# Two-layer mixture of experts with a recurrence between: the second layer's dispatch in two sets of tokens, its last block's shared expert in the slot loop

### Which function is being tuned?

```python
# x: (32, 128, 128); 4096 tokens of 128 numbers
x = x + _L0_ffn_ref(_L0_cond_ref(fside_BxS_0, cond_1024, x, coeffs), ...)   # 8 experts, top 2, gelu
x = x + _L1_ffn_ref(_L1_cond_ref(x, cond_1024, Wx, Wh, b), ...)

def _L1_cond_ref(x, h0, Wx, Wh, b):
    xp = jnp.einsum('ntd,dh->nth', x, Wx) + b
    def step(prev_h, xp_t):
        next_h = jnp.tanh(xp_t + prev_h @ Wh)
        return (next_h, next_h)
    _, h = jax.lax.scan(step, h0, jnp.swapaxes(xp, 0, 1))
    return jnp.swapaxes(h, 0, 1)

def _L1_ffn_ref(x, ln_scale, ln_bias, gate_w, Wg, Wu, Wd, sWg, sWu, sWd):
    xf = x.reshape(-1, H)
    xn = layernorm(xf) * ln_scale + ln_bias
    probs = softmax(xn @ gate_w.T)
    w = top-2 of probs, scaled to sum 1, as a row of 8
    out = _swiglu(xf, sWg, sWu, sWd)                       # the shared expert
    for e in range(8):
        out = out + w[:, e:e + 1] * _swiglu(xf, Wg[e], Wu[e], Wd[e])
    return out.reshape(B, S, H)
```

### Which lines change?

The tokens of layer 2 go to two sets of regions: blocks 0 to 5 with a table of 55 slots, blocks 6 and 7 with a table of 23. The first table is made during the last block of the recurrence, and its rows are loaded then, into buffers that lie in the raw expert weights instead of the recurrence's states. After the last step the loop begins with 4 slots of 128 tokens that do block 7's shared expert; the 78 expert slots follow. Block 7's router, positions, counts and the second table are spread over iterations of this loop by `POST_AT`; its 8 scatters go between the scatters of results (`SCATTER_AT`). The results of blocks 0 to 5 are read back after slot 55's results have landed, and blocks 0 to 2 are added and stored within the loop (`ADD_AT`). In the recurrence, the shared expert of blocks 0 to 6 is one plain float matmul per half of 256 columns instead of three on split operands, and ScalarE's copies of the state, the sum and the high part, and VectorE's low part, are gone. The slots' own expert matmuls stay split in three.

```diff
+SPLIT = 6
...
+PART_BLOCKS = (NB, SPLIT, NB - SPLIT)
+SLOTS = tuple(TOPK * n * BLK // P + E - 1 for n in PART_BLOCKS)
+SHARED_SLOTS = NT
+READ = 4
+WIDE = tuple(-(-n // READ) * READ for n in SLOTS)
+ROWS_AT_COL, PADS_AT_COL = WIDE, tuple(2 * n for n in WIDE)
+LAYER_SLOTS = SLOTS[0], SLOTS[1] + SLOTS[2]
...
-PAIR_AT, SILU_AT, DOWN_AT = ((4, 5), (8, 9)), (6, 10), ((10, 11), (14, 15))
...
+PAIR_AT, SILU_AT, DOWN_AT = (((3, 4), (7, 8)), ((9, 10), (11, 12))), (6, 11), ((12, 13), (15, 15))
...
-GAP_FILL, ROUTER_FILL = (14, 12, 10), 16
...
+GAP_FILL = 14, 12
...
+POST_AT = {"logits": 2, "one": 3, "two": 5, "gates": 8, "rows": 9, "ranks": 10, "ends": 13, "blocks": 14, "slots": 16}
+SCATTER_AT, PADS_AT, ADD_AT = range(6, 6 + 3 * NT * TOPK, 3), 32, (70, 73, 76)
...
+        slot_bufs = [list(carve(buf, (ROWS_RING, ROW), (2, HID), (2, HID), (2, HID))) for buf in (hT[:, BLK:], wgu)]
+        rows, silu_row, act_row, act_col = ([bufs[k] for bufs in slot_bufs] for k in range(4))
...
+            sp.wait_ge(wgu_split, E)
+            slot_rows(1, lambda: finish_regions(2))
+            slot_rows(2)
+            results_landed(1, SLOTS[1])
+            for n in range(SPLIT):
+                load_parts(n)
+            for n in range(len(ADD_AT)):
+                sp.wait_ge(summed, n + 1)
+                for q in range(4):
+                    sp.dma_start(y_quarters[q][:, n, :], base[q * B:(q + 1) * B, n, :]).then_inc(y_out, 16)
+            results_landed(1, LAYER_SLOTS[1])
+            for n in range(SPLIT, NB):
+                load_parts(n)
+            for n in range(len(ADD_AT), NB):
...
+            def scatter1(n, middle=lambda: None):
+
+                pool.wait_ge(b_free, b_use(n) + 1)
+                pool.wait_ge(pos_ready[1], n + 1)
+                pool.sem_inc(scatter_go, 1)
+                for t in range(NT):
                     if t == 1:
                         middle()
-                    paced = layer == 1 and n + 2 < NB
-                    if t == tiles_of[layer] - 1 and n == (NG, NB)[layer] - 1:
-                        pool.sem_inc(nearly_sent[layer], 1)
                     for k in range(TOPK):
-                        if paced:
-                            pool.wait_ge(h_done, STEPS * (n + 2) + 2 * (TOPK * t + k + 1))
-                        pool.indirect_dma_start(regions[layer], bass.IndirectOffsetOnAxis(ap=poss[layer][q][:, t, k:k + 1], axis=0),
-                                                hrows[layer][:, q, t, k, :], None).then_inc(scattered[layer][q], 16)
+                        i = TOPK * t + k
+                        if n + 2 < NB:
+                            pool.wait_ge(h_done, STEPS * (n + 2) + (2 * i + 2 if n < SPLIT - 1 else 3 * i // 2 + 2))
+                        send(1, n, t, k)
...
+            for n in range(NB - 1):
                 if n + 4 < NB:
                     add_one(n + 4)
-                scatter(1, n, n % 2, b_free, b_use(n) + 1, lambda: inv_std(n + 1) if n + 1 < NB else None)
-            scatter_results(1)
+                scatter1(n, lambda: inv_std(n + 1))
+            pool.wait_ge(b_free, b_use(NB - 1) + 1)
+            pool.wait_ge(pos_ready[1], NB)
+            pool.sem_inc(scatter_go, 1)
+            for r in range(LAYER_SLOTS[1]):
+                send_result(1, r)
+                if r in SCATTER_AT:
+                    send(1, NB - 1, *divmod(SCATTER_AT.index(r), TOPK))
...
-                        if s == STATE_AT:
-                            copy_state(i - 1)
-                        if s == CAST_AT:
-                            cast_state(i - 1, 1 - p)
...
+                if i == SPLIT + 1:
+                    find_blocks(1)
+                    make_table(1)
+                elif i >= 2:
+                    positions(1, i - 2, p)
                 if before:
                     variance1(i - 1, 1 - p)
-                    multiply(i - 1, 0)
                     logits1(i - 1)
                     choose(1, i - 1)
+                    multiply(i - 1, 0)
+                    gates(1, i - 1, 1 - p)
                     multiply(i - 1, 1)
-                    gates(1, i - 1, 1 - p)
-                if not ahead:
+                if i >= SPLIT:
                     positions(1, i - 1, 1 - p)
-                    split_state(i, p)
-
-            def last_block(n, p):
-
-                variance1(n, p)
-                logits1(n)
-                choose(1, n)
-                gates(1, n, p)
-                positions(1, n, p)
-                multiply(n, 0)
-                find_ends(1)
-                add_shared(n - 1, 1 - p)
-                make_table(1, lambda: multiply(n, 1))
-                add_shared(n, p)
...
+                if i == SPLIT:
+                    find_ends(1)
...
+            def add_shared_slot(q):
+
+                dve.wait_ge(result_ready[1], q + 1)
+                tile = base[:, NB - 1, q * P:(q + 1) * P]
+                dve.tensor_tensor(tile, result_ps[:, q % 2, 0:D], tile, ALU.add).then_inc(y_ready[1], 1)
+
+            def finish(q):
+                if q < SHARED_SLOTS:
+                    add_shared_slot(q)
+                else:
+                    gate_result(1, q - SHARED_SLOTS)
...
             def slots1():
-                lag = DOWN_LAG[1]
-                split_turned(0)
-                split_turned(1)
-                for j in range(SLOTS):
-                    multiply_slot(j)
-                    if j + 2 < SLOTS:
-                        split_turned(j + 2)
-                    if j >= lag:
-                        gate_result(1, j - lag)
-                for j in range(SLOTS - lag, SLOTS):
-                    gate_result(1, j)
+                lag, last = DOWN_LAG[1], NB - 1
+                add_shared(last - 1, (last - 1) % 2)
+                variance1(last, last % 2)
+                for q in range(SHARED_SLOTS + LAYER_SLOTS[1]):
+                    multiply_slot(q)
+                    r = q + 2 - SHARED_SLOTS
+                    if 0 <= r < LAYER_SLOTS[1]:
+                        split_turned(r)
+                    if q >= lag:
+                        finish(q - lag)
+                    if q == POST_AT["logits"]:
+                        logits1(last)
+                    if q == POST_AT["one"]:
+                        choose_one(1, last)
+                    if q == POST_AT["two"]:
+                        choose_two(1)
+                    if q == POST_AT["gates"]:
+                        gate_values(1, last)
+                    if q == POST_AT["rows"]:
+                        gate_rows(1, last, last % 2)
+                    if q == POST_AT["ranks"]:
+                        positions(1, last, last % 2)
+                    if q == POST_AT["ends"]:
+                        find_ends(2)
+                    if q == POST_AT["blocks"]:
+                        find_blocks(2)
+                    if q == POST_AT["slots"]:
+                        make_table(2)
+                    if q in ADD_AT:
+                        add_parts(ADD_AT.index(q))
+                for q in range(SHARED_SLOTS + LAYER_SLOTS[1] - lag, SHARED_SLOTS + LAYER_SLOTS[1]):
+                    finish(q)
...
+            def shared_gate_and_up(q):
+
+                if q >= 2:
+                    pe.wait_ge(slot_act[1], q - 1)
+                else:
+                    pe.wait_ge(prod_done, NC * (NB - 1))
+                mm(up_ps[:, q % 2, :], hT[:, hcols(NB - 1, q * P, P)], sw_raw[:, 0:2 * HID]).then_inc(up_ready[1], 1)
...
+            def slots1():
+
+                lag, last, count = DOWN_LAG[1], NB - 1, SHARED_SLOTS + LAYER_SLOTS[1]
+                experts = {}
+
+                def down(q):
+                    if q < SHARED_SLOTS:
+                        slot_down(1, q, sw_raw, 2 * HID)
+                    else:
+                        slot_down(1, q, wd, experts.pop(q - SHARED_SLOTS) * HID)
+
+                state_rows(last)
+                for q in range(count):
+                    r = q - SHARED_SLOTS
+                    if 0 <= r + 2 < LAYER_SLOTS[1]:
+                        turn_rows(1, r + 2)
+                    if r < 0:
+                        shared_gate_and_up(q)
+                    else:
+                        d, j = (1, r) if r < SLOTS[1] else (2, r - SLOTS[1])
+                        if j == 0:
+                            pe.wait_ge(table_ready[d], 1)
+                        if j % READ == 0:
+                            for k, e in enumerate(table_values(pe, d, j, READ, E - 1)[:SLOTS[d] - j]):
+                                experts[r + k] = e
+                        gate_and_up(q, experts[r])
+                    if q == 1:
+                        logits1(last, range(NT))
+                    if q == POST_AT["ranks"]:
+                        ranks(1, last)
+                    if q:
+                        turn_act(1, q - 1)
+                    if q >= lag:
+                        down(q - lag)
+                turn_act(1, count - 1)
```

(155 more changed lines are left out.)

449 lines of the change are left out of this document (202 added, 247 removed).

### What did one profiled run look like?

One profiled execution on the slowest core, in us unless ns is written; L12 is line 12 of the kernel. 1 busy time (PEld: TensorE's weight loads), 2 busy tenths in 40 slices (PEclk: granted clock), 3 DMA queues, 4 the chain that ended last, 5 costly groups with the idle time before them and its releaser, 6 DMA issues.

```text
span 503.3 us, 10089 instructions
## 1 busy us (share of the span) xinstructions
PE 406.7 (81%) x2457; PEld 337.9 (67%) x2457; DVE 323.5 (64%) x1223; ACT 220.4 (44%) x675; POOL 287.7 (57%) x298
## 2 busy tenths in 40 slices
PE   2979675423999999849999999997599999999900
PEld 1546545312999999736888888885468888888800
DVE  4898884720788888711577887775726666666626
ACT  2211206001777777604666555651035555555500
POOL 1327777772677777733146666666616666666610
PEclk9997695575999999959999899995889999999965
DMA  5992111213434342124401111111234333331168
GB/s 161 310 335 67 53 55 54 90 48 79 119 107 113 107 107 80 55 82 154 126 16 40 37 39 44 37 40 42 87 90 113 94 90 95 88 95 55 48 204 312
DMA packets 48620, 49.92 MB, mean 99 GB/s; under 512 B 8811, under 2 KB 37686, under 8 KB 48438
## 3 DMA queue, kind: packets, MB, share of 16 engines
q1 hardware_dynamic: 38710, 30.17, 21.6%
q0 software_dynamic: 8704, 17.97, 10.8%
q10 hardware_dynamic: 1152, 1.14, 0.6%
HBM read 28.00 MB, written 21.25 MB: 98 GB/s over the span
## 4 chain that ended last, share of the span: by engine, by line
PE 57%; POOL 15%; DVE 10%; DMA 8%; issue 7%; ACT 1%; SPq 1%; ACTq 1%; POOLq 0%; DVEq 0%
PE banks L1037 45%; POOL regions L416 12%; PE banks L1041 8%; PE banks L1103 3%; DMA parts<-results 2%; POOL results L433 2%; DMA regions<-parts,pos 1%; DMA regions<-first_w,pos 1%; DMA results<-stream,y_dest 1%; POOL rstd L421 1%; DMA hT<-regions 1%; DVE in_lo L884 1%; DVE parts L681 1%; SPq L379 1%; DMA xpow<-in_fside_BxS 1%
## 5 line engine op out<-in xcount | busy, mean ns | idle before, releaser
L433 POOL DMA_INDIRECT results<-stream,y_dest x144 | 138.0, 959 | 79.1 <-DVE stream L852 62.0
L416 POOL DMA_INDIRECT regions<-first_w,pos x64 | 62.1, 970 | 42.6 <-ACT hT L530 24.1
L416 POOL DMA_INDIRECT regions<-parts,pos x64 | 63.6, 994 | 34.6 <-issue 19.2
L514 ACT COPY hT<-banks 128x256 f32<-128x256 f32 x144 | 55.2, 383 | 3.4 <-PE banks L1041 3.1
L1041 PE MATMUL banks<-const_sb,hT 128*128 128x128 f32 x288 | 55.2, 273 | 0.1
L530 ACT ACTIVATE hT<-banks,pcol 128x32 f32<-128x32 f32 x128 | 36.8, 287 | 42.0 <-PE banks L1037 40.9
L948 DVE TENSOR_TENSOR hT<-hT,banks 128x256 f32<-128x256 f32 x72 | 30.4, 422 | 38.3 <-ACT hT L613 38.3
L1103 PE MATMUL banks<-const_sb,hT 128*128 128x128 f32 x144 | 40.5, 281 | 17.8 <-DMA hT<-regions 17.8
L1041 PEld LDWEIGHTS banks<-const_sb,hT 128*128 128x128 f32 x288 | 40.4, 141 | 17.3 <-DVE hT L948 0.6
L1037 PEld LDWEIGHTS banks<-hT,wh 128*128 128x128 f32 x256 | 41.5, 193 | 15.4 <-ACT hT L530 9.3
L1037 PE MATMUL banks<-hT,wh 128*128 128x32 f32 x256 | 49.3, 275 | 0.2 <-ACT hT L530 0.2
(11 more groups left out here) (154 smaller groups left out, 890.4 us busy)
## 6 DMA issues: line engine op xcount, KB each, us to landing
hT<-regions SPq DMA_DIRECT2D x144, 65.0 KB
parts<-results SPq DMA_DIRECT2D x16, 512.0 KB, 3.6
results<-stream,y_dest POOLq DMA_INDIRECT x144, 2.3
base<-in_x SPq DMA_DIRECT2D x12, 128.0 KB, 3.3
regions<-const_sb SPq DMA_DIRECT2D x18, 65.0 KB, 2.6
first_w<-in_L_ffn_W SPq DMA_DIRECT2D x1, 1024.0 KB, 7.6
first_w<-in_L_ffn_W SPq DMA_DIRECT2D x2, 512.0 KB, 9.5
first_w<-in_L_ffn_b SPq DMA_DIRECT2D x1, 1024.0 KB, 8.9
```

The source lines that it names most:

```text
L416: pool.indirect_dma_start(regions[layer], bass.IndirectOffsetOnAxis(ap=poss[layer][q][:, t, k:k + 1], axis=0), hrows[layer][:, q, t, k, :] ...
L433: pool.indirect_dma_start(results[layer], bass.IndirectOffsetOnAxis(ap=y_dest[:, s:s + 1], axis=0), y_row[:, s, :], None).then_inc(results ...
L514: nc.scalar.copy(act_col[:, j % 2, :], act_turned_ps[:, j % 2, 0:HID]).then_inc(act_copied[layer], 1)
```

### How fast was the old version?

| what | value |
|---|---|
| time, median of 3 runs | 503.94 us (503.25 to 504.46) |
| the profiled execution: its own time, its span | 505.51 us, 503.3 us |
| busy share of the span: TensorE, weight loads, VectorE, ScalarE, GpSimd | 81%, 67%, 64%, 44%, 57% |
| mean granted TensorE clock | 0.88 |
| share of the chain that ended last: TensorE, GpSimd, VectorE, DMA | 57%, 15%, 10%, 8% |

### Faster or slower?

Run time went up by 2.8%.

The changed kernel takes 517.75 us (median of 10 runs, 515.11 to 520.64), against 503.6 for the kernel before in the same comparison: a ratio of 1.028, with a 95% interval of 1.025 to 1.032. The forecast was 483. The profiled execution has a span of 514.3 us, 11.0 more than before.

What follows compares the result with a forecast made beforehand. It took three successive stages as the bound: the wait after the last tanh, slots at 1.46 us with TensorE busy, and the end. Its terms, -25 + 8.8 + 4 + 3 - 11 = -20 us, gave 483 us, range 474 to 493.

Steps and rivals of the forecast that it cites:

- The recurrence's own steps I take as unchanged, since tanh and its matmul set them: In the recurrence: the steps keep their length, because tanh and its matmul set them; no term in the sum.
- block 6's products behind the first table: In the last recurrent block: the first table delays block 6's products, an estimated 3 us added.
- From the last recurrent step to the first expert slot: After the recurrence: an earlier first table and four shared slots bring the first expert slot to about 346, 25 us earlier.
- At the end: After the last result sent: only two blocks are still loaded, 12.4 us instead of 23.5, so 11 us less.
- TensorE has little to do after the last tanh: Between last tanh and first expert matmul: router, counts, table and row loads take 32.4 us, TensorE having little to do.
- 6 more of them: In the slot loop: six more expert slots at 1.46 us each give back 8.8 us.
- The stalls of block 7's router between the slots: In the slot loop: block 7's router runs on VectorE between slots, stalls of an estimated 4 us.
- The rival that was named: In the slots: VectorE's chains and GpSimd's sends stretch 1.46 to 1.75 us, adding 23, for 506; same 0.02, slower 0.04.
- GpSimd was closer to the end than the sum had it: In the slot loop: GpSimd's 86 sends take 108 us, under the slots' 114, and should not set the end.

### Why was the prediction wrong?

**The main cause.** The changed kernel is slower because of the order in which the recurrence's side work is queued, and not because of the split dispatch. The change moved VectorE's first product of the shared expert from ahead of the router's logits to behind the router's choice, and ScalarE's copies of the rows from steps 3 and 4 (counted from 0) to 1 and 2. With both put back (the copies together with the logits' matmuls, which the change had moved one step earlier) and all else of the change kept, the kernel takes 493.5 us instead of 517.75: 24 us less, and 2.2% less than before the change. With the order of VectorE's products alone put back it takes 507.8. That new order put into the old kernel, by itself, made that 545.7 us, in a single run, instead of 504.9. Of the 30.1 us by which the recurrence grew, 5.0 are left when both orders are put back.

**The step that failed** was "The recurrence's own steps I take as unchanged, since tanh and its matmul set them". The prediction looked at what the steps do, and at whether the engines had time, and not at the order of the queues. It saw the delay only for block 6's products behind the first table, at 3 us. The recurrence went from 109.8 to 139.9 us. In blocks 2, 3, 5 and 6, and briefly in block 1, TensorE reaches a matmul of the shared expert that must wait for VectorE's product. In block 5 VectorE has the silu at 313.5 + 0.6 = 314.1 us, but stands at the router's logits until 315.87, waiting for GpSimd's `rstd` (the layer norm's inverse deviation), and then does the router's choice until the product at 318.93. TensorE idles 2.49 us, and the next recurrent matmul, which needs none of this, is queued behind. The Trainium skill, "TensorE: Matmul & The Clock Gate", section "Architectural detail: the array is 16× 32×32, not 1× 128×128", states that the queues of ScalarE and VectorE are strictly first in, first out; the trace agrees, with a product that could start at 314.1 left until 318.93. The wait could be read ahead of the run: the old trace had the logits at 319.42, 7.5 us into a block of 13.2, and the diff put the product behind them and the matmul that needs it at the 12th step.

**The clock took about as much again, by an estimate.** TensorE's idle before the product comes to 10.7 us in five waits. Against the kernel with both orders put back, the recurrence is 25.1 us longer (139.9 and 114.8), so some 14 us, an estimate, are steps at a low clock. In block 5, where the clock stayed at 1.00, the wait cost 16.5 - 14.1 = 2.4 us against the same block with both orders put back. Blocks 2, 3 and 6, where the clock went to 0.50 during the wait or right behind it, lost 4.1 to 5.7 us. After such a wait a step took 2.13 us where it takes 1.10 at full clock; with matmuls put into the wait, the chain still waited, but the steps right behind went back to 1.10, and the time fell from 517.75 to 512.5. The Trainium skill, the same page, section "HAM oscillation — how this bites in real kernels", describes waits that put TensorE back to half clock, so that each next piece of work starts slow. These runs agree, with steps of 2.13 and 1.10 us. That is not all of it: in blocks 4 and 7 no matmul waited for the product, and the clock went to 0.50 at 294 and 345 us while TensorE was busy. With both orders put back block 4 keeps its clock, and block 7 does not. What makes it fall there is open.

**Undoing one wait uncovered the next.** With the order of the products put back alone, a block could run in 13.9 us, and in the block behind it ScalarE's early copies met scatters that had not landed: 1.59 us of wait, 1.31 us of idle TensorE, and then a clock of 0.50, for a block of 21.2 us. In the changed kernel, whose blocks are slower, the trace has no such wait of ScalarE.

**What the prediction had right.** From the last recurrent step to the first expert slot it gave 25 us back; the rows show 24.1. At the end it gave 11 back; they show 10.5. (Its remark that TensorE has little to do after the last tanh holds in part: in the old trace TensorE was busy for 23.0 of those 32.4 us, 10.2 of them with filler matmuls.) A slot without side work kept its pace (1.47 us before, 1.48 after, medians), so 6 more of them cost the 8.8 that the sum has. The first part of the kernel, which it left out, has one slot less; it was 3.0 us shorter in this trace, but only 0.7 to 1.3 in the traces of three variants with the same first part, and what sets it was not looked into.

**What was mis-sized.** The stalls of block 7's router between the slots were put at 4 us. The slots' stage grew by 18.5 us, and 6 slots of 1.47 explain 8.8 of that; 9.7 are left. Five long gaps between slots, from 375 to 402 us, where block 7's router, ranks and second table are worked on, make 5.6 of them. Three more, at 481 to 494 us, make 1.9: there VectorE adds blocks 0 to 2 within the loop, for which the sum had no term. The rest is spread thinly. The two longest gaps are 3.66 and 3.36 us instead of 1.47, at the ranks and at the second table. The timeline of the changed kernel around the first of them:

```profile
384.05 0.39 PE L1094 MATMUL banks<-wgu_lo,state_hi 128*128 x1
...
384.51 0.30 PE L1094 MATMUL banks<-rt_mask,const_sb 128*128 128x32 f32 x2
...
385.99 0.81 PE L1094 MATMUL banks<-rt_mask,const_sb 128*128 128x24 f32 x6
386.15 0.42 DVE L974 TENSOR_TENSOR wgu<-wgu,banks 128x256 f32<-128x256 f32 x1
...
387.71 0.39 PE L1094 MATMUL banks<-wgu_lo,state_hi 128*128 x1
```

Here the router's work stands in both queues at once: TensorE does ranks and counts from 384.51 to 386.8, and VectorE makes this slot's product only at 386.15. TensorE's 2.3 us account for the gap. In the second gap TensorE idles 1.64 us, for a product that stands behind the table's chain on VectorE. These stalls are still there in the kernel of 493.5 us: its slots' stage took 127.6 us, 18.7 more than before where 12.8 were forecast, and these 5.9 us are more than half of what separates it from the 483 that were forecast. Another 2 are in the recurrence, which grew by 5.0 there and was given 3, for the first table.

**The rival that was named** (VectorE's chains and GpSimd's extra sends stretch each slot to 1.75 us, for 506) was not what made it slower: the slots' stage came to 127.4 / 78 = 1.63 us a slot, 5.7 us over the forecast's 8.8 + 4 of growth, while the recurrence grew by 30.1, and for that no rival was set up. GpSimd was closer to the end than the sum had it: its first send is at 390.16, after block 7's positions, and its 86 sends then left it little idle time; the last result was made at 500.3 and sent at 501.3.

### What carries over to other kernels?

Where a serial chain shares its queue with side work, read the diff for order as well as for amounts: for each matmul queued between two steps, find what it waits for, and the time in the old trace when that will be ready under the new order. Here a wait of 2.5 us ahead of a step cost the chain that much, and in three blocks of four another 1.7 to 3.3 us in clock; lighter side work did not pay for a product that came later. When one wait is taken away, look at what the faster stage now runs into before judging the rest of the change.

### What did the runs show of the hardware that had not been expected?

The low clock came after short waits: after 1.31 us of idle TensorE in one block and 2.5 in others the granted clock went to 0.50. It did not come every time: block 5 of the changed kernel idled 2.49 us and stayed at 1.00. And it came without a wait: in block 4 of the changed kernel it went from 1.00 to 0.50 at 294 us, with TensorE busy in all of the 18.1 us of the block. With the products' order put back alone, blocks of the same code took 13.9 and 21.2 us in one execution. That kernel spread over 503.9 to 510.2 us in eight of its ten runs, and the one whose blocks 1 to 6 keep their clock stayed within 493.1 to 494.1 in four; that the falls of the clock make this spread was not tested.
